# A retention layer between two spectral layers on eight cores: earlier transfers of the predecessors' tokens, a shorter head normalisation, and a new order of work on every engine

**Trace summary.** The page is one execution under the profiler, slowest core; times in us unless marked ns, Lnnn a source line. Parts: engine busy times, 40 slices in busy tenths (PEclk is TensorE's granted clock), DMA queues, the critical chain, the costliest instruction groups (busy, mean ns, idle before and its releaser), DMA issues.

```text
span 41.6 us, 1217 instructions; the slowest of 8 cores (40.4 to 41.6 us)
## 1 busy us (share of the span) xinstructions
PE 36.7 (88%) x433; PEld 28.1 (68%) x433; DVE 26.6 (64%) x86; ACT 20.2 (49%) x56; POOL 19.1 (46%) x40
## 2 busy tenths in 40 slices
PE   1999999999999999999799999999999897976400
PEld 1241798778899544689588989898989674853200
DVE  0000606128998899889969999492747499877600
ACT  0009444532760079999999430647262656171300
POOL 4820050985199999999369200005050634034000
PEclk9999999999999999999999999999999999999995
DMA  0279689989500000000000000000000000003021
GB/s 0 12 172 321 77 240 263 278 252 329 217 16 0 0 0 0 0 0 16 0 8 8 0 0 16 0 0 0 16 0 0 0 0 0 8 10 116 0 82 44
DMA packets 2310, 2.60 MB, mean 62 GB/s; under 512 B 384, under 2 KB 1792, under 8 KB 2304
## 3 DMA queue, kind: packets, MB, share of 16 engines
q1 hardware_dynamic: 1584, 1.72, 16.8%
q10 hardware_dynamic: 720, 0.80, 6.8%
HBM read 2.26 MB, written 0.26 MB: 61 GB/s over the span
## 4 chain that ended last, share of the span: by engine, by line
PE 84%; DVE 4%; issue 3%; ACT 2%; DVEq 0%
PE bank L835 10%; PE bank L700 10%; PE bank L790 8%; PE bank L841 6%; PE bank L855 6%; PE bank L782 5%; PE bank L737 5%; PE bank L745 5%; PE bank L753 4%; PE bank L762 3%; PE bank L796 3%; PE bank L866 2%; PE bank L822 2%; ACT y_t L376 2%; PE bank L705 2%
## 5 line engine op out<-in xcount | busy, mean ns | idle before, releaser
L257 POOL TENSOR_TENSOR sgr<-sg,rstd 128x256 f32<-128x256 f32 x3 | 1.8, 616 | 7.9 <-DVE rstd L567 7.9
L547 DVE TENSOR_TENSOR probs<-bank,causal 128x512 f32<-128x512 f32 x8 | 5.0, 682 | 0.4 <-PE bank L782 0.4
L700 PE MATMUL bank<-const-bfloat16-1.0 128*128 128x512 bf16 x10 | 4.2, 576 | 0.8 <-PEq L1015 0.8
L835 PE MATMUL bank<-v_o,probs 128*64 128x33 f32 x128 | 4.5, 224 | 0.0
L835 PEld LDWEIGHTS bank<-v_o,probs 128*64 128x64 f32 x128 | 4.1, 138 | 0.3 <-issue 0.2
L790 PE MATMUL bank<-wvg,x1t_o 128*128 128x512 f32 x8 | 3.6, 592 | 0.0
L264 POOL TENSOR_TENSOR xb<-x,mu_b 128x128 f32<-128x128 f32 x4 | 1.8, 454 | 3.8 <-DVE x L589 3.8
L855 PE MATMUL bank<-wo_t,y_t 128*128 128x128 f32 x16 | 2.7, 288 | 0.6 <-ACT y_t L376 0.6
L198 POOL TENSOR_TENSOR xm_o<-x_o,bn_o 128x256 f32<-128x256 f32 x2 | 1.2, 615 | 4.3 <-DVE bn_o L457 4.3
L449 DVE TENSOR_SCALAR neg_im<-front_im_t 128x128 f32<-128x128 f32 x1 | 0.2, 227 | 4.3 <-DMA front_im_t<-front_im 4.3
L347 ACT ACTIVATE v_o<-bank,iv_o 128x256 f32<-128x256 f32 x4 | 1.7, 471 | 2.7 <-PE bank L790 2.7
(11 more groups left out here) (132 smaller groups left out, 95.0 us busy)
## 6 DMA issues: line engine op xcount, KB each, us to landing
tab_p<-keys_pre SPq DMA_DIRECT2D x1, 512.0 KB, 8.9
x_p<-x_pre SPq DMA_DIRECT2D x1, 256.0 KB, 6.4
wvg<-w_vg SPq DMA_DIRECT2D x1, 256.0 KB, 7.7
cos_sin<-turns ACTq DMA_DIRECT2D x1, 256.0 KB, 9.1
out<-res SPq DMA_DIRECT2D x4, 64.0 KB, 1.6
wqk<-w_qk ACTq DMA_DIRECT2D x1, 192.0 KB, 6.6
front_im_t<-front_im ACTq DMA_DIRECT2D x1, 128.5 KB, 3.5
front_re_t<-front_re SPq DMA_DIRECT2D x1, 128.0 KB, 3.3
```

The lines of the kernel that those rows point to most:

```text
L257: tt(sgr[:, t, :, :], sg[:, t, :, :], rstd[:, t, :].rearrange("p (h o) -> p h o", o=1).to_broadcast([128, HEADS, VAL]), ALU.mult).then_inc ...
L547: tt(probs[:, pair, r, :, :, :], ps_sc[pair][r].rearrange("p (t f i) -> p t f i", t=2, f=2), causal[:].rearrange("p (o u i) -> p o u i", o ...
L700: mm(ps[:], bright[:, 0:128], bright, start=True, stop=True)
L835: mm(ps_o[t][i:i + QUERIES, h * VA:(h + 1) * VA], probs[:, pair, r, n, f, i:i + QUERIES], v_o[:, t, h, :], start=(h == 0), stop=True, skip ...
```

**Timings so far.**

- time, median of 3 runs: 42.95 us (42.85 to 43.33)
- the profiled execution's own time: 43.3 us
- its span on the slowest core, core 5: 41.6 us (the cores: 40.4 to 41.6)
- granted TensorE clock, mean of that core: 0.989
- PE busy: 36.7 us, 88% of the span
- DVE, ACT, POOL busy: 26.6, 20.2, 19.1 us
- chain that ended last: PE 84%, DVE 4%, issue 3%, ACT 2%
- probs, L547 (x8): 682 ns each on DVE
- ms, L553 (x4): 416 ns each on DVE
- sgr, L257 (x3): 616 ns each on POOL
- x_p, one transfer of 256 KB: 6.4 us from issue (at 1.70 us) to landing
- wqk, wvg: 6.6 and 7.7 us from issue to landing

**Reference program.**

```python
# x: (4, 1024, 128) float32
x = x + 0.5 * ffn(layernorm(x))
x = x + attn(layernorm(x))
x = x + 0.5 * ffn(layernorm(x))

# ffn: real part of ifft(fft(x) @ w) + bias, w is 128 x 128 complex

# attn: 8 heads, key width 16, value width 32
q, k, v, g = x @ wq, x @ wk * 16 ** -0.5, x @ wv, x @ wg
qr = q * cos + _rotate_every_two(q) * sin
kr = k * cos + _rotate_every_two(k) * sin
qk = jnp.einsum('bhik,bhjk->bhij', qr, kr) * mask[None]     # causal, with decay
denom = jnp.clip(jnp.abs(qk.sum(-1, keepdims=True)), 1.0, None)
qk = qk / denom
out = jnp.einsum('bhij,bhjd->bihd', qk, vr)
out = out * jax.lax.rsqrt(jnp.mean(out * out, axis=-1, keepdims=True) + EPS)   # EPS = 1e-5
out = jax.nn.silu(g) * out.reshape(b, s, 256)
return out @ wo
```

**Change tried.**

- The predecessors' tokens come in two transfers of 128 KB, one on each queue, the third of its queue; on ScalarE's queue that is ahead of the query and key weights.
- The ones column of the values is scaled by sqrt(1e-5 * 32), so that the square of column 33 carries that factor; the floor is scaled on the host. `floored` writes its maximum back over that column, and one sum over 33 columns replaces a sum of 32 and `head_weights`.
- o is multiplied by the gate on VectorE (`gated`) while the weight is still being made, and by the inverse root on GpSimd (`gated_scaled`), for all four chunks; before, GpSimd scaled the gate and VectorE multiplied o for three chunks, and VectorE did both for the last.
- The last statistics of chunks 2 and 3 take one instruction over each value twice, without the aggregation.
- Two of the ten broad matmuls go, banks of PSUM are given out anew (as slices of one tensor), and the order of work is new on all engines.

```diff
...
 RMS_EPS = 1e-5
...
@@ -154,7 +157,7 @@
         def _(sp):
             sp.dma_start(fr_re[:], front_re).then_inc(s_fre, 16)
             sp.dma_start(x_o[:, 0:2, :], x_own[0]).then_inc(s_xo0, 16)
-            sp.dma_start(x_p[:], x_pre).then_inc(s_xp, 16)
+            sp.dma_start(x_p[:, 0:2, :], x_pre[0]).then_inc(s_xp0, 16)
             sp.dma_start(wvg[:], w_vg).then_inc(s_wvg, 16)
             sp.dma_start(floor_t[:], floor).then_inc(s_floor, 16)
             sp.dma_start(tab_p[:], keys_pre).then_inc(s_tab_p, 16)
...
             def ones_of_values():
                 pool.wait_ge(s_r2, 1)
-                nc.gpsimd.tensor_copy(
-                    v_o[:, :, :, VAL], r2_o[:].rearrange("p (t o) -> p t o", o=1).to_broadcast([128, OWN, HEADS])
-                ).then_inc(s_vones, 1)
+                nc.gpsimd.tensor_scalar(
+                    v_o[:, :, :, VAL], r2_o[:].rearrange("p (t o) -> p t o", o=1).to_broadcast([128, OWN, HEADS]),
+                    DEN_SCALE, None, ALU.mult).then_inc(s_vones, 1)
...
-            def gate_scaled(t):
-                pool.wait_ge(s_sg, t + 1)
+            def gated_scaled(t):
+                pool.wait_ge(s_og, t + 1)
                 pool.wait_ge(s_rstd, t + 1)
-                tt(sgr[:, t, :, :], sg[:, t, :, :],
+                tt(heads(y[:, t, :]), og[:, t, :, :],
                    rstd[:, t, :].rearrange("p (h o) -> p h o", o=1).to_broadcast([128, HEADS, VAL]),
-                   ALU.mult).then_inc(s_sgr, 1)
+                   ALU.mult).then_inc(s_y, 1)
...
@@ -268,23 +272,25 @@
             centered(x_o, xm_o, bn_o, 1, s_xo1, s_bn1o, s_xmo)
             biased(xm_o, xhb_o, 0, s_xmo, s_xhbo)
             biased(xm_o, xhb_o, 1, s_xmo, s_xhbo)
+            centered(x_p, xm_p, bn_p, 0, s_xp0, s_bn1p, s_xmp)
+            centered(x_p, xm_p, bn_p, 1, s_xp1, s_bn1p, s_xmp)
+            biased(xm_p, xhb_p, 0, s_xmp, s_xhbp)
+            biased(xm_p, xhb_p, 1, s_xmp, s_xhbp)
             means_biased(0)
-            centered(x_p, xm_p, bn_p, 0, s_xp, s_bn1p, s_xmp)
-            biased(xm_p, xhb_p, 0, s_xmp, s_xhbp)
-            centered(x_p, xm_p, bn_p, 1, s_xp, s_bn1p, s_xmp)
-            biased(xm_p, xhb_p, 1, s_xmp, s_xhbp)
             key_tables()
             normalized(0)
             normalized(1)
+            floor_scaled()
             second_roots()
-            floor_scaled()
+            ones_of_values()
             means_biased(1)
-            ones_of_values()
             keys_before(0)
+            keys_before(1)
             keys_summed()
-            gate_scaled(0)
-            gate_scaled(1)
-            gate_scaled(2)
+            gated_scaled(0)
+            gated_scaled(1)
+            gated_scaled(2)
+            gated_scaled(3)
...
@@ -295,6 +301,7 @@
             copy, activate = nc.scalar.copy, nc.scalar.activation
             act.dma_start(fr_im[:], front_im).then_inc(s_fim, 16)
             act.dma_start(x_o[:, 2:4, :], x_own[1]).then_inc(s_xo1, 16)
+            act.dma_start(x_p[:, 2:4, :], x_pre[1]).then_inc(s_xp1, 16)
             act.dma_start(wqk[:], w_qk).then_inc(s_wqk, 16)
             act.dma_start(tab_o[:], keys_own).then_inc(s_tab_o, 16)
...
             def head_root(t):
-                act.wait_ge(s_w8, t + 1)
-                activate(root[:, t, :], w8[:, t, :], ACT.Sqrt, scale=1.0 / VAL).then_inc(s_root, 1)
+                act.wait_ge(s_ms, t + 1)
+                activate(root[:, t, :], ms[:, t, :], ACT.Sqrt, scale=1.0 / VAL).then_inc(s_root, 1)
...
             def third_sd(t):
-                act.wait_ge(s_mv3, t - 1)
-                activate(sd3[:, t:t + 1], mv3[:, t, 1:2], ACT.Sqrt, bias=eps_t[:]).then_inc(s_sd3, 1)
+                act.wait_ge(s_bn3, t)
+                activate(sd3[:, t:t + 1], bn3[:, t, 2:3], ACT.Sqrt, scale=1.0 / D, bias=eps_t[:]).then_inc(s_sd3, 1)
...
                 act.wait_ge(s_x2t_ps, t + 1)
                 copy(x2t[:, t, :], ps_y[t][:, X2T]).then_inc(s_x2t, 1)
+            own_sd(0)
             first_copy()
-            own_sd(0)
-            transposed(xt_o, ps_xto, 0, s_xto_ps, s_xto)
             half_bias()
             own_sd(1)
+            transposed(xt_o, ps_xto, 0, s_xto_ps, s_xto)
+            transposed(xt_o, ps_xto, 1, s_xto_ps, s_xto)
             matrix_centered()
-            transposed(xt_o, ps_xto, 1, s_xto_ps, s_xto)
+            transposed(xt_p, ps_xtp, 0, s_xtp_ps, s_xtp)
+            transposed(xt_p, ps_xtp, 1, s_xtp_ps, s_xtp)
+            pre_sd(bn_p, sd_p, s_bn1p, s_sd1p)
             matrix_whole()
             transposed(x1t_o, ps_x1to, 0, s_x1to_ps, s_x1to)
-            transposed(xt_p, ps_xtp, 0, s_xtp_ps, s_xtp)
             transposed(x1t_o, ps_x1to, 1, s_x1to_ps, s_x1to)
-            pre_sd(bn_p, sd_p, s_bn1p, s_sd1p)
-            transposed(xt_p, ps_xtp, 1, s_xtp_ps, s_xtp)
-            values(0)
             pre_sd(bn2_p, sd2_p, s_bn2p, s_sd2p)
             silu_table()
+            values(0)
             values(1)
             values(2)
             values(3)
             transposed(x1t_p, ps_x1tp, 0, s_x1tp_ps, s_x1tp)
             transposed(x1t_p, ps_x1tp, 1, s_x1tp_ps, s_x1tp)
             gate(0)
-            keys_transposed(0)
             gate(1)
             gate(2)
-            keys_transposed(1)
+            keys_transposed(0)
             gate(3)
             root_table()
+            keys_transposed(1)
             moments()
             state_copy(0)
             o_squares(0)
             state_copy(1)
             head_root(0)
+            o_squares(1)
             state_copy(2)
-            o_squares(1)
-            state_copy(3)
             head_root(1)
             o_squares(2)
-            y_transposed(0)
+            state_copy(3)
             head_root(2)
             o_squares(3)
+            y_transposed(0)
             y_transposed(1)
-            x2_transposed(0)
             head_root(3)
             y_transposed(2)
-            x2_transposed(1)
+            x2_transposed(0)
             third_sd_pair()
             y_transposed(3)
+            third_sd(2)
+            x2_transposed(1)
             x2_transposed(2)
-            third_sd(2)
             x2_transposed(3)
             third_sd(3)
...
-            def head_sums(t):
-                dve.wait_ge(s_osq, t + 1)
-                nc.vector.tensor_reduce(ms[:, t, :], osq[:, t, :, 0:VAL], AX.X, ALU.add).then_inc(s_ms, 1)
-
             def floored(t):
                 dve.wait_ge(s_osq, t + 1)
                 dve.wait_ge(s_flv, 1)
-                tt(den[:, t, :], osq[:, t, :, VAL], floor_v[:, t, :], ALU.max).then_inc(s_den, 1)
-
-            def head_weights(t):
+                tt(osq[:, t, :, VAL], osq[:, t, :, VAL], floor_v[:, t, :], ALU.max).then_inc(s_den, 1)
+
+            def head_sums(t):
                 dve.wait_ge(s_den, t + 1)
-                dve.wait_ge(s_ms, t + 1)
-                stt(w8[:, t, :], den[:, t, :], RMS_EPS * VAL, ms[:, t, :], ALU.mult, ALU.add).then_inc(s_w8, 1)
+                nc.vector.tensor_reduce(ms[:, t, :], osq[:, t, :, :], AX.X, ALU.add).then_inc(s_ms, 1)
...
             def head_inverse(t):
                 dve.wait_ge(s_root, t + 1)
                 nc.vector.reciprocal(rstd[:, t, :], root[:, t, :]).then_inc(s_rstd, 1)
             def gated(t):
-                dve.wait_ge(s_sgr, t + 1)
                 dve.wait_ge(s_osq, t + 1)
-                tt(heads(y[:, t, :]), heads(ps_o[t][:, OUT])[:, :, 0:VAL], sgr[:, t, :, :], ALU.mult).then_inc(s_y, 1)
-
-            def last_gated():
-                dve.wait_ge(s_osq, OWN)
-                dve.wait_ge(s_sg, OWN)
-                tt(sgr[:, OWN - 1, :, :], heads(ps_o[OWN - 1][:, OUT])[:, :, 0:VAL], sg[:, OWN - 1, :, :], ALU.mult
-                   ).then_inc(s_og, 1)
-
-            def last_scaled():
-                dve.wait_ge(s_rstd, OWN)
-                dve.wait_ge(s_og, 1)
-                tt(heads(y[:, OWN - 1, :]), sgr[:, OWN - 1, :, :],
-                   rstd[:, OWN - 1, :].rearrange("p (h o) -> p h o", o=1).to_broadcast([128, HEADS, VAL]), ALU.mult
-                   ).then_inc(s_y, 1)
+                dve.wait_ge(s_sg, t + 1)
+                tt(og[:, t, :, :], heads(ps_o[t][:, OUT])[:, :, 0:VAL], sg[:, t, :, :], ALU.mult).then_inc(s_og, 1)
...
             def third_stats(t):
                 dve.wait_ge(s_x2, t + 1)
-                nc.vector.bn_stats(bn3[:, t, :], x2[:, t, :]).then_inc(s_bn3, 1)
-                dve.wait_ge(s_bn3, t)
-                nc.vector.bn_aggr(mv3[:, t, :], bn3[:, t, :]).then_inc(s_mv3, 1)
+                twice = x2[:, t, :].rearrange("p (f o) -> p f o", o=1).to_broadcast([128, D, 2])
+                nc.vector.bn_stats(bn3[:, t, :], twice).then_inc(s_bn3, 1)
...
@@ -614,38 +602,37 @@
             negative()
             stats(x_o, bn_o, 0, s_xo0, 16, s_bn1o)
-            second_copy()
             stats(x_o, bn_o, 1, s_xo1, 16, s_bn1o)
             own_inverse(0)
             own_inverse(1)
+            second_copy()
```

(177 more changed lines are left out.)

**After the run.** Faster: a run takes 2.8% less time than it did.

The changed kernel takes 41.88 us (median, 41.84 to 42.12) against 43.03 us for the kernel before in the same comparison: a ratio of 0.972, 95% interval 0.967 to 0.977. The forecast was 41.6 us with a range of 40.9 to 42.7.

The account below looks back on a forecast made before the run. The prediction took TensorE, 84% of the chain of waits, to bound the kernel. From 42.95 us it took 1.0 (front) and 0.5 (tail), giving 41.45, then added 0.15 for new waits: 41.6 us, range 40.9 to 42.7.

Parts of the forecast that it names:

- The front: Work up to the second scores: earlier inverse, roots and gates, and two broad matmuls gone, together 1.0 us gained.
- the predecessors' second inverse root: On VectorE, ahead of the first scores: comes near 14.2 us instead of 15.76, with roots and gates 1.3 us earlier.
- the first scores: On TensorE, held until 20.66 us by the predecessors' last key product: could begin near 19.4 us.
- the larger hole: TensorE's wait ahead of the first scores, until the predecessors' last key product ends at 20.66 us.
- the two broad matmuls: At the front on TensorE: their removal gives 0.43 us, included in the front's 1.0 us.
- the table load on ScalarE: Ahead of the second scores: their keys are copied behind this 1.28 us load, near 21.9 us, so they gain less.
- The tail: From last squares to last transposition of y, 3.8 us becomes about 3.4, TensorE setting the end; 0.5 us gained in all.
- the transposition moved out of the chunks: In TensorE's tail order: moving one transposition out of the chunks gives 0.2 us more.
- lost behind the last transposition: The last steps of the tail lose about 0.1 us to two transforms put ahead.
- The shorter head weight: Head weight arithmetic in the tail: lies beside the chain, no gain counted.
- The rival: Second inverse stays at 15.8, second scores start 0.7 us later, tail returns 0.1: 43.6 us; slower given 0.08.

**Why the time was forecast well, and two of its terms were not.**

**The main cause.** The gain lies wholly behind the scores. TensorE now transposes y of chunks 0 to 2 in a row and then projects them in a row, where before each transposition waited for a round of copy, projection and transform; and the shorter arithmetic of the head weights has y of chunk 2 ready in time for that order. From the start of the last squares on ScalarE to the end of the last result, 7.24 us before became 6.15 us after, on every core, and the stretch from the moments to the last squares fell from 10.57 to 10.33 us, as one transposition of y left it. Together that is 1.33 us, and the measured times differ by 1.15. With the tail of the change alone on the kernel before, the ratio was 0.971, and with its front alone 0.999.

**The front: forecast 1.0 us, measured nothing.** The forecast had the predecessors' second inverse root near 14.2 us, and it came at 14.19 (15.76 before). The step that failed was the next one, that all behind it would follow: the first scores were forecast near 19.4 and started at 20.27 (20.68 before), and the moments started at 21.80 on the slowest core and at 21.79 before. The profile of before could have warned of it. The forecast called the wait ahead of the first scores the larger hole in TensorE's work, but the timeline of before has 0.27 us there and lists no other wait of TensorE between 5 and 20 us; with the 0.43 us of the two broad matmuls that is about 0.7 us to gain, an estimate, and not 1.0. What the inverse had gained, 1.57 us, was given back in two stretches. From the inverse to the first product of the predecessors' keys VectorE took 3.81 us before (19.57 - 15.76) and 4.80 us after (18.99 - 14.19), 0.99 us more, and from that product to the moments 2.22 us passed before and 2.81 after, 0.59 us more. In them:

- About 0.6 us of the first stretch was only order, read from the traces and not tested by a run. The last of the own second statistics and the variances, which VectorE did ahead of that inverse before, now come behind it: the first own-key product starts 1.00 us behind the inverse (15.19), where it was 0.09 us (15.85). The first queries now come behind it too, but the second ones have gone further back in exchange. VectorE is busy 10.0 to 10.2 of the 11 us from 9 to 20 us before the change, and 10.4 to 10.7 after it, so a reordering there mostly moves work. The chain of before, 84% TensorE, had hidden that VectorE was nearly as full.
- 0.40 us of it was GpSimd's work beside VectorE's: the second own-key sum took 1.11 us where it began at 17.36, 0.05 us behind a GpSimd step of 0.61 us. With that GpSimd step moved away it took 0.69 us, and the moments came 0.40 us earlier against the inverse. Most of this came with the new head arithmetic: GpSimd scales the ones column in 0.33 us, where it copied it in 0.24. In the three kernels that had the new front and the old copy, the sum took 0.83 us on every core, and the moments came 0.26 us earlier against the inverse (on one core of the 24, 0.17). The Trainium skill, in "SBUF — State Buffer", section "Who interferes with whom", states that a VectorE instruction with two inputs in SBUF contends with a GpSimd instruction that reads SBUF, and that the one that issues later is blocked. The trace agrees for this GpSimd step: the two overlapped by 0.56 us and the sum lasted 0.42 us longer, and with the old copy by 0.28 and 0.14 us. It does not agree for every GpSimd step; the last section has one that cost nothing.
- About 0.4 us of the second stretch was the key sums of the predecessors. The change put both on GpSimd, 1.41 us in sequence, and TensorE waited 0.36 us for them ahead of the moments. With one of them back on VectorE, the moments came 0.35 to 0.45 us earlier against the inverse. The other 0.2 us stay open.

The last two are shown in the traces, as distances from the inverse. The kernel's time, with either undone, was 42.00 and 41.92 us beside 41.88, too coarse to show 0.4 us.

The forecast took the table load on ScalarE, ahead of the copy of the second scores' keys, as what would hold TensorE at the second scores. Those keys were copied by 22.01 us, close to the 21.9 named, but the moments stood ahead of the second scores in TensorE's list and held them until 22.86 (22.87 before).

**The two broad matmuls.** The forecast took their 0.43 us into the sum. With two such matmuls put back into the changed kernel the ratio was 0.979 (0.971 to 0.988) in place of 0.972 (0.967 to 0.977). Whether they cost 0.4 us or nothing is not settled.

**The tail: forecast 0.5 us, measured 1.33.** The forecast was right that TensorE sets the end and not the last y (ready 2.29 us behind the squares, forecast 2.5). It was wrong in the size of TensorE's work between the last squares and the last transposition of y: 3.4 us forecast, 2.64 measured. The forecast gives only the sum; about 3.4 comes out if a projection is priced at the 0.68 us that one takes alone in the chain of before, three times. In a row the three take 1.47 us, 0.49 each; that would be 0.57 of the 0.76 us missed. The other two terms were right in size: 0.24 us for the transposition moved out of the chunks (forecast 0.2) and 0.04 us lost behind the last transposition (forecast 0.1).

**The shorter head weight.** The forecast had it beside the chain, worth nothing. This was wrong for the new order. The chain after the change runs through chunk 2's weight and its scaling on GpSimd, since three transpositions stand in a row and TensorE waits for the third. With the old arithmetic in the new orders the stretch from the last squares to the end took 6.83 us, with the new one 6.15, so the arithmetic is worth 0.68 us there. In the old orders it was worth 0.01 us (7.23 against 7.24), although it had the last y ready a microsecond earlier: there each transposition waits for a round of copy, projection and transform of 1.67 us. The two halves need each other.

**The rival.** The forecast's way to a slower kernel, 43.6 us, asked for the predecessors' second inverse to stay at 15.8 us. It did not.

So the total came out 0.28 us from the measured median because a front term that was 1.0 us too large met a tail term that was 0.8 us too small. That the two errors nearly cancelled is luck.

**What to carry to other kernels.**

A step that finishes earlier is a gain only as far as the same engine has nothing left of what it put off; add up the busy share of each engine in the stretch, not only the chain's, before a reordering is priced. Price matmuls that will stand in a row from rows where they stand in a row. Where a chain and an order limit the same stretch, changing either alone may show little or nothing: 0.01 us for the arithmetic and 0.41 for the order here, 1.09 together.

**What the hardware showed that was not expected.**

- A VectorE step that starts just behind a long GpSimd step can last until that one is over, however small it is. The mean of the first statistics, two values a row, two of its inputs in SBUF, took 0.38 us at 10.26 and 1.02 us at 12.91, ending at 13.93; the timeline of core 4 after the change:

```profile
12.85 1.06 POOL L196 TENSOR_TENSOR ks_o<-tab_o 128x512 f32<-128x512 f32 x1
12.91 1.02 DVE L492 SCALAR_TENSOR_TENSOR mu<-zmean,half_bias_centered,bn_o 128x2 f32<-128x2 f32 x1
```

  On every core of every kernel with the new front it ended within 0.03 us of the end of that GpSimd step, and lasted 0.59 to 1.02 us by how late it began. It lies ahead of the inverse; it was not tried what the kernel takes without it.
- Not every overlap costs. GpSimd's inverse roots, which read two tiles of 128x4 from SBUF, ran beside VectorE's first own-key sum for 0.51 us, and the sum took the same 0.69 us as the second one does with no GpSimd step beside it. Here the measurement goes against the rule of the Trainium skill that is cited above, and the measurement decides. What sets this GpSimd step apart was not tried. The lines of core 4 after the change:

```profile
15.77 1.04 POOL L223 TENSOR_TENSOR r_o<-ve_o,neg_half 128x4 f32<-128x4 f32 x1
...
16.30 0.69 DVE L522 TENSOR_TENSOR kr_o<-tc_o,ts_o 128x512 f32<-128x512 f32 x1
```

- TensorE began its real work at two rates on the cores of one execution, and the granted clock does not tell them apart. Before the change, this pair of matmuls took 0.39 us on core 4 and 0.63 us on core 5, with the granted clock at 1.00 from 4.4 to 6.5 us on both:

```profile
4.57 0.39 PE L706 MATMUL bank<-front_im_t 128*128 128x128 f32 x2
...
4.96 0.63 PE L706 MATMUL bank<-front_im_t 128*128 128x128 f32 x2
```

  The starts of such pairs lie 0.22 to 0.23 us apart on core 4 and 0.42 to 0.43 on core 5. What decides it between cores was not tried; it is much of the 1.1 us by which the slowest core trails the fastest ahead of the moments.
